# Finding the experts with one job per partition ahead of the tokens, and the second quarter's products on VectorE

## The chip, the cores and the metric

One core of a Trainium2 chip runs the kernel; seven cores are idle. The metric is the device time of one execution in microseconds (us). TensorE (PE) multiplies, VectorE (DVE), ScalarE (ACT) and GpSimd (POOL) work on elements, SyncE (SP) issues plain DMAs; GpSimd also issues the indirect ones. Each engine runs its instructions in program order; engines wait for each other through semaphores only.

## The reference, cut to what matters

A transformer block over 2 x 1024 tokens of width 256 in float32: adaptive layer norm, a chunked linear attention with 16 heads, a second adaptive layer norm, and a mixture of experts. The part around the change is the mixture:

```python
x = hidden_states.reshape(-1, H)                       # 2048 tokens x 256
routing_probs = softmax(x @ gate_w.T)                  # 16 experts
topk_w, topk_idx = top_k(routing_probs, 4); topk_w /= topk_w.sum(-1)
shared = silu_mul(x @ shared_gate_up.T, 704) @ shared_down.T
shared = shared * sigmoid(x @ shared_gate_vec.T)
for e in range(16):                                    # inner width 176
    sparse += (silu_mul(x @ w_gu[e].T, 176) @ w_d[e].T) * combine[:, e]
out = x_in + gb * (shared + sparse)
```

`silu_mul(g, u)` is silu(g) * u.

## The kernel before, in words

The tokens are 16 tiles of 128. Attention runs over the 16 tiles in a software pipeline and writes each tile's normalised rows `h` both to memory (`h_rows`) and transposed into `h2T`. Then come the stages that the change touches.

**Shared expert.** It is done in four quarters of 512 tokens. Quarter q has six blocks m = 0 to 5 of its 704 inner columns (five of 128 and a tail of 64). TensorE writes the gate half of block m to PSUM bank 2*(m%2) and the up half to the bank behind it (`shared_hidden`, L1455 to L1475); ScalarE takes silu of the first into `s_silu[m%2]` and copies the second into `s_up[m%2]` (L563, L575; for the tail L567, L579); GpSimd multiplies them into `s_hid[:, m]` (`shared_mult`, L744). Then `shared_down` and `shared_down_tail` (L1548, L1552) multiply by `ws_d` for each of the quarter's four tiles, and ScalarE scales the result into `acc` (L637). The first quarter and the first blocks of the second overlap the end of attention; quarters three and four come after the experts.

**Routing.** VectorE finds the four experts of each token. `count_tokens` on TensorE counts them; from the counts VectorE works out where each (token, choice) pair goes (L1097 to L1111): jobs are blocks of 128 rows of one expert, 79 in all (`NJ`). Then VectorE writes the list's operands: for each of the 64 (tile, choice) pairs one `row_hot` (L1117, 128x128 bf16) and one `blk_hot` (L1118, 128x79 bf16), and raises `hot_done` after each tile. TensorE's `place_tokens(t)` (L1541) multiplies the four pairs of tile t into `ROUTE_BANK`; in TensorE's order these stand between the blocks of the second quarter, and the last, for tile 15, stands ahead of the second quarter's last two down products (L1625 to L1653). After tile 15 VectorE decodes the bank into `token_of` and `choice_of` (L1122 to L1128) and raises `tokens_done`.

**Which expert a job has.** A job's expert is the number of experts whose last block ends at or before it. VectorE compares all 79 jobs with all 16 experts on a single partition (L1130, 1x1264), adds up (L1132) and takes the smaller of that and 15 (L1133). These three stand behind `tokens_done`. TensorE loads the expert of a job from `job_expert` with `load_expert`.

**Jobs.** GpSimd gathers the 128 rows of a job from `h_rows` by `token_of` (L772) and scatters its result to `y_rows` by `choice_of` (L777), in the order gather 0 to 6, then from gather 7 on one scatter behind each gather. TensorE's step s (`job_step`) holds x (transpose of job s, L1595), g (gate and up product of job s-1, L1602), h (transpose of the product of job s-2, L1613) and y (down product of job s-3, L1620). Behind the jobs come quarters three and four, and VectorE adds up the rows.

## Time and profile before

| | us |
|---|---|
| median of 3 timed runs | 510.49 (509.56 to 510.69) |
| the profiled execution's own time | 509.9 |
| its span, first to last instruction | 508.1 |
| busy: TensorE / VectorE / ScalarE / GpSimd | 480.8 / 294.2 / 208.7 / 322.6 |

The difference between the profiled execution's time and its span, 1.8 us, lies around the instructions. Starts in all views are counted from the start of the span. A line number such as L772 is that of the source line that made the instruction. The granted TensorE clock is 0.9 or more of full speed in every slice of the page after the first three.

### The profile page before, as it was taken

The page shows a single profiled execution, that of the slowest core. Times are in us where ns is not written, and L with a number is a line of the kernel's source. Part 1 is how long each engine was busy: PE and PEld are TensorE (multiplying, and loading weights), DVE is VectorE, ACT ScalarE, POOL GpSimd, SP SyncE. Part 2 cuts the span into 40 slices and gives each one's busy share as a digit, 9 for nine tenths or more (in the row PEclk, how much of TensorE's full clock was granted, in tenths as well). Part 3 has the DMA queues.
Part 4 walks back from the last instruction along what each step waited for, and adds up shares of the span by engine and source line. Part 5 has one row for each costly group of instructions (what it writes and reads, how often), then busy time and mean ns, then how long its engine had stood idle before and what let it go on. Part 6 is the DMA issues. An engine that isn't in the chain of part 4 may idle for free.

```text
span 508.1 us, 9664 instructions
## 1 busy us (share of the span) xinstructions
PE 480.8 (95%) x2774; PEld 314.2 (62%) x2774; DVE 294.2 (58%) x830; ACT 208.7 (41%) x550; POOL 322.6 (63%) x326
## 2 busy tenths in 40 slices
PE   5889999999998998998799999999999999999996
PEld 4255656666655544746477777777777776645645
DVE  1479998888898433999222222222222222289996
ACT  2355566665654344123433334433334333324030
POOL 2327999888877562042677777777777777665130
PEclk9989999999999999999999999999999999999999
DMA  9959100000000004700233333333333334339901
GB/s 277 363 161 388 36 13 12 23 12 22 11 14 21 12 21 96 137 8 0 84 99 101 102 105 104 105 105 104 104 104 100 99 102 103 97 110 350 306 32 63
DMA packets 36506, 52.11 MB, mean 103 GB/s; under 512 B 6557, under 2 KB 29997, under 8 KB 36335
## 3 DMA queue, kind: packets, MB, share of 16 engines
q1 hardware_dynamic: 27759, 28.96, 18.4%
q0 software_dynamic: 7584, 20.72, 13.1%
q10 hardware_dynamic: 1120, 1.87, 1.1%
q8 instruction: 26, 0.43, 0.3%
q14 instruction: 17, 0.14, 0.1%
HBM read 36.98 MB, written 14.56 MB: 101 GB/s over the span
## 4 chain that ended last, share of the span: by engine, by line
PE 74%; DVE 11%; issue 5%; POOL 4%; DMA 3%; SPq 2%; ACT 1%; DVEq 0%; POOLq 0%
PE score_bank L1602 17%; PE score_bank L1471 11%; PE o_bank L1620 6%; PE y_bank L1620 6%; PE x_bank L1272 4%; DVE row_hot L1117 4%; PE v_bank L1286 3%; PE score_bank L1595 3%; PE score_bank L1315 2%; PE y_bank L1403 2%; PE o_bank L1338 2%; DVE blk_hot L1118 2%; DMA xg<-h_rows,token_of 2%; PE x_bank L1613 2%; PE v_bank L1613 2%
## 5 line engine op out<-in xcount | busy, mean ns | idle before, releaser
L1145 DVE TENSOR_TENSOR hid<-sg,score_bank 128x176 f32<-128x176 f32 x79 | 26.7, 338 | 147.8 <-ACT sg L628 147.8
L1602 PE MATMUL score_bank<-w_gu,xeT 128*128 x316 | 106.6, 460 | 0.0
L772 POOL DMA_INDIRECT xg<-h_rows,token_of x79 | 77.8, 984 | 33.3 <-issue 22.9
L777 POOL DMA_INDIRECT y_rows<-ys,choice_of x79 | 78.2, 989 | 30.0 <-issue 20.1
L1471 PE MATMUL score_bank<-h2T,ws_gu 128*128 128x512 f32 x160 | 72.5, 597 | 1.7 <-issue 1.7
L744 POOL TENSOR_TENSOR s_hid<-s_silu,s_up 128x512 f32<-128x512 f32 (+1 forms) x24 | 35.4, 1484 | 55.1 <-ACT s_up L575 19.7
L1602 PEld LDWEIGHTS score_bank<-w_gu,xeT 128*128 128x128 f32 x316 | 53.8, 190 | 16.8
L711 POOL TENSOR_TENSOR rms<-ss_eps,half_neg 128x16 f32<-128x16 f32 x16 | 46.6, 2910 | 13.1 <-DVE ss_eps L930 12.9
L1471 PEld LDWEIGHTS score_bank<-h2T,ws_gu 128*128 128x128 f32 x160 | 29.3, 190 | 33.1 <-issue 32.9
L628 ACT ACTIVATE sg<-score_bank 128x176 f32<-128x176 f32 x79 | 25.1, 318 | 56.4 <-PE score_bank L1602 56.4
L1620 PE MATMUL o_bank<-w_d,hidT 88*128 x160 | 41.2, 379 | 0.0
L1620 PE MATMUL y_bank<-w_d,hidT 88*128 x156 | 40.1, 379 | 0.0
L891 DVE TENSOR_TENSOR probs_all<-score_bank,decay_t 128x512 f32<-128x512 f32 x64 | 39.6, 680 | 0.0
L1595 PE MATMUL score_bank<-ident,xg 128*128 128x128 f32 x158 | 30.7, 275 | 4.1 <-DMA xg<-h_rows,token_of 4.1
L1272 PE MATMUL x_bank<-w_qk,hT 128*128 128x512 f32 x64 | 32.7, 636 | 0.6 <-DMA w_qk<-in_Wk 0.6
L693 POOL TENSOR_TENSOR rope_b<-qk,rope_t 128x256 f32<-128x256 f32 x16 | 18.3, 1143 | 22.3 <-ACT qk L483 15.0
L624 ACT COPY xeT<-score_bank 128x256 f32<-128x256 f32 x79 | 29.7, 376 | 4.3 <-PE score_bank L1595 3.5
L1595 PEld LDWEIGHTS score_bank<-ident,xg 128*128 128x128 f32 x158 | 21.4, 141 | 14.4 <-DMA xg<-h_rows,token_of 6.2
L1286 PE MATMUL v_bank<-w_vg,hT 128*128 128x512 f32 x64 | 30.2, 594 | 0.0
L1620 PEld LDWEIGHTS o_bank<-w_d,hidT 88*128 88x128 f32 x160 | 27.2, 190 | 2.3
L632 ACT COPY ys<-y_bank 128x256 f32<-128x256 f32 x39 | 14.5, 373 | 33.3 <-PE y_bank L1620 33.3
L632 ACT COPY ys<-o_bank 128x256 f32<-128x256 f32 x40 | 14.9, 373 | 31.7 <-PE o_bank L1620 31.7
(196 smaller groups left out, 881.6 us busy)
## 6 DMA issues: line engine op xcount, KB each, us to landing
w_gu<-y_rows SPq DMA_DIRECT2D x16, 512.0 KB, 6.3
w_gu<-in_expert_gu SPq DMA_DIRECT2D x1, 5632.0 KB
w_d<-in_expert_d SPq DMA_DIRECT2D x1, 2816.0 KB
h_rows<-h SPq DMA_DIRECT2D x16, 128.0 KB, 1.7
out_rows<-result SPq DMA_DIRECT2D x16, 128.0 KB, 1.7
x_all<-in_x SPq DMA_DIRECT2D x2, 640.0 KB, 8.2
ws_gu<-in_shared_gu SPq DMA_DIRECT2D x2, 640.0 KB, 7.2
xg<-h_rows,token_of POOLq DMA_INDIRECT x79, 2.8
```

What stands on the lines that cost most here:

```text
L624: act.copy(xeT[u % 2][:, :, :], bank[u % 2][:, 0:D].rearrange("p (k t) -> p k t", k=KC)).then_inc(xeT_done, 1)
L711: pool.tensor_tensor(rms[k % B][:, :], ss_eps[k % B][:, :], half_neg[:, :], ALU.pow).then_inc(rms_done, 1)
L744: pool.tensor_tensor(s_hid[:, m, 0:n], s_silu[m % 2][:, 0:n], s_up[m % 2][:, 0:n], ALU.mult).then_inc(s_hid_done, 1)
L772: pool.indirect_dma_start(xg[s % 4][:, :], None, h2_rows, bass.IndirectOffsetOnAxis(ap=token_of[:, s:s + 1], axis=0)).then_inc(gathered[s ...
L777: pool.indirect_dma_start(y_rows, bass.IndirectOffsetOnAxis(ap=choice_of[:, s:s + 1], axis=0), ys[s % 4][:, :], None).then_inc(y_stored[s ...
L891: dve.tensor_tensor(probs[k % B][:, g], score_bank[g][:, :, :], decay_t[:, g, :, :], ALU.mult).then_inc(probs_done, 1)
L1272: last = pe.matmul(x_bank[:, :], hT[k % B][:, c, :], w_qk[:, c, :], start=(c == 0), stop=(c == KC - 1))
L1286: last = pe.matmul(v_bank[:, :], hT[k % B][:, c, :], w_vg[:, c, :], start=(c == 0), stop=(c == KC - 1))
L1471: last = pe.matmul(bank[2 * (m % 2) + g], ws_gu[:, k, g, m * P:(m + 1) * P], h2T[:, k, q * 512:(q + 1) * 512], start=(k == 0), stop=(k == ...
L1595: last = pe.transpose(bank[u % 2][:, k * P:(k + 1) * P], xg[u][:, k * P:(k + 1) * P], ident[:, :])
L1602: last = pe.matmul(bank[2 + (u + 1) % 2][:, 0:2 * I_E], xeT[(u + 1) % 2][:, k, :], w_gu_flat[:, bass.ds(e * (KC * 2 * I_E) + k * 2 * I_E, ...
L1620: last = pe.matmul(bank[6 + (u + 1) % 2][:, 0:D], hidT[(u + 1) % 2][:, h, :], w_d_flat[:, bass.ds(e * (2 * D) + h * D, D)], start=(h == 0) ...
```

## The change

In the second quarter, blocks 0 to 4, ScalarE copies the up half no longer: VectorE multiplies `s_silu` by the up half straight out of its PSUM bank. For block 5, the tail, ScalarE still copies and VectorE multiplies two SBUF operands. VectorE does the six products between the list's operands: blocks 0 and 1 behind tile 3, block 2 behind tile 5, 3 behind 8, 4 behind 11 and 5 behind 12. GpSimd does none of them. TensorE's up half of blocks 2 to 4 waits for the product that read its bank.

Job experts: the comparison puts one job on each partition (128x16, against `token_id`, the partition's number), a reduce makes one number per partition, both right behind the list and ahead of the wait for `tokens_ready`. TensorE transposes that column into one row of `ROUTE_BANK`'s second 128 columns between the second quarter's third and fourth down product, once `token_of` is written; VectorE takes the smaller of that row and 15.

```diff
--- before.py
+++ after.py
@@ -55,11 +55,17 @@
 GROUP = P // RW
 GROUPS = NT // GROUP
 CODE_BITS = 14
+PRODUCTS_BEHIND = {3: (0, 1), 5: (2,), 8: (3,), 11: (4,), 12: (5,)}
 
 
 def routed(tiles):
 
     return tiles // GROUP + (tiles - 1) // GROUP if tiles > 0 else 0
+
+
+def up_copies(block):
+
+    return block - max(0, min(block, 2 * SM - 1) - SM)
 
 
 def at_least(eng, semaphore, value):
@@ -236,8 +242,8 @@
         blk_hot = rt("blk_hot", [P, NT, TOPK, NJ], BF16)
         scratch = rt("scratch", [P, NJ * E])
         placed = scratch[:, 0:NQ * E].rearrange("p (q e) -> p q e", e=E)
-        job_ge = scratch[0:1, :].rearrange("p (j e) -> p j e", e=E)
-        job_sum = rt("job_sum", [1, NJ])
+        job_ge = rt("job_ge", [P, E])
+        job_sum = rt("job_sum", [P, 1])
         slot_val = rt("slot_val", [P, NJ])
         slot_code = rt("slot_code", [P, NJ], I32)
         slot_tile = rt("slot_tile", [P, NJ], I32)
@@ -289,6 +295,7 @@
         gap_done, exp_done, gate_th_done = sem("gap_done"), sem("exp_done"), sem("gate_th_done")
         iota_done, before_done, route, counts_ready, masks_done = sem("iota_done"), sem("before_done"), sem("route"), sem("counts_ready"), sem("masks_done")
         top_done, index_done, choice_done, onehot_done = sem("top_done"), sem("index_done"), sem("choice_done"), sem("onehot_done")
+        job_sum_done, job_row_ready = sem("job_sum_done"), sem("job_row_ready")
         hot_done, tokens_ready, tokens_done, experts_done = sem("hot_done"), sem("tokens_ready"), sem("tokens_done"), sem("experts_done")
         gates_done = sem("gates_done")
         s_gu_ready, s_silu_done, s_up_done, s_hid_done, s_y_ready, s_y_done = (sem("s_gu_ready"), sem("s_silu_done"), sem("s_up_done"), sem("s_hid_done"),
@@ -318,6 +325,7 @@
         w_gu_flat = w_gu[:, :, :, :].rearrange("p e k n -> p (e k n)")
         w_d_flat = w_d[:, :, :, :].rearrange("p e c n -> p (e c n)")
         ROUTE_BANK, COUNT_BANK = bank[4], bank[5]
+        JOB_ROW = ROUTE_BANK[0:1, P:2 * P]
         DOWN_BANKS = ((6, 7, 4, 6), (6, 7, 5, 6), (6, 7, 4, 5))
 
         def mod_bank(i):
@@ -637,17 +645,15 @@
                 act.activation(acc[:, n, :], down_bank(q, t), ACT.Copy, scale=shared_gate[:, n:n + 1]).then_inc(s_y_done, 1)
 
             silu_shared(1, 0)
-            copy_shared(1, 0)
             act.wait_ge(logits_done, 2 * GROUPS)
             act.activation(shared_th[:, :], logits[:, :, E], ACT.Tanh, scale=0.5).then_inc(gate_th_done, 1)
             silu_shared(1, 1)
-            copy_shared(1, 1)
             act.wait_ge(gates_done, 1)
             for t in range(SHARED_T):
                 keep_shared(0, t)
             for m in range(2, SM):
                 silu_shared(1, m)
-                copy_shared(1, m)
+            copy_shared(1, SF)
             act.wait_ge(gap_done, 1)
             act.activation(weight_e[:, :, :], gap[:, :, :], ACT.Exp).then_inc(exp_done, 1)
             for t in range(SHARED_T):
@@ -739,7 +745,7 @@
                 if m == 0:
                     at_least(pool, s_y_ready, q * SHARED_T)
                 pool.wait_ge(s_silu_done, q * SM + m + 1)
-                pool.wait_ge(s_up_done, q * SM + m + 1)
+                pool.wait_ge(s_up_done, up_copies(q * SM + m + 1))
                 n = 4 * P if m < SF else 2 * P
                 pool.tensor_tensor(s_hid[:, m, 0:n], s_silu[m % 2][:, 0:n], s_up[m % 2][:, 0:n], ALU.mult).then_inc(s_hid_done, 1)
 
@@ -763,10 +769,6 @@
                 decay_keys(s - 2)
                 mult_fill(s - 4, 2)
                 rms_norm(s - 3)
-
-            for q in range(1, EARLY):
-                for m in range(SM):
-                    shared_mult(q, m)
 
             def gather_job(s):
                 pool.indirect_dma_start(xg[s % 4][:, :], None, h2_rows,
@@ -1110,6 +1112,18 @@
             dve.tensor_copy(slot_blk[:, :], slot_blk_i[:, :])
             link(dve.tensor_copy(slot_row[:, :], slot_row_i[:, :]))
 
+            def shared_product(m):
+                i = SM + m
+                dve.wait_ge(s_silu_done, i + 1)
+                if m == 0:
+                    dve.wait_ge(s_y_ready, SHARED_T)
+                if m < SF:
+                    dve.wait_ge(s_gu_ready, 2 * i + 2)
+                    dve.tensor_tensor(s_hid[:, m, :], s_silu[m % 2][:, :], bank[2 * (m % 2) + 1], ALU.mult).then_inc(s_hid_done, 1)
+                else:
+                    dve.wait_ge(s_up_done, up_copies(i + 1))
+                    dve.tensor_tensor(s_hid[:, m, 0:2 * P], s_silu[m % 2][:, 0:2 * P], s_up[m % 2][:, 0:2 * P], ALU.mult).then_inc(s_hid_done, 1)
+
 
             for t in range(NT):
                 for k in range(TOPK):
@@ -1117,6 +1131,12 @@
                     dve.tensor_scalar(row_hot[:, t, k, :], iota_b[:, :], slot_row[:, q:q + 1], row_value[:, 0:1], ALU.is_equal, ALU.mult)
                     last = dve.tensor_scalar(blk_hot[:, t, k, :], iota_b[:, 0:NJ], slot_blk[:, q:q + 1], 2.0 ** (1 + q), ALU.is_equal, ALU.mult)
                 last.then_inc(hot_done, 1)
+                for m in PRODUCTS_BEHIND.get(t, ()):
+                    shared_product(m)
+
+
+            link(dve.tensor_scalar(job_ge[:, :], block_end[:, :], token_id[:, 0:1], None, ALU.is_le))
+            dve.tensor_reduce(job_sum[:, :], job_ge[:, :], AX.X, ALU.add).then_inc(job_sum_done, 1)
 
             dve.wait_ge(tokens_ready, 1)
             link(dve.tensor_copy(slot_val[:, :], ROUTE_BANK[:, 0:NJ]))
@@ -1127,10 +1147,8 @@
             link(dve.scalar_tensor_tensor(slot_empty[:, :], slot_val[:, :], 0.0, empty_row[:, :], ALU.is_equal, ALU.mult))
             dve.tensor_tensor(choice_of[:, :], slot_code[:, :], slot_empty[:, :], ALU.add).then_inc(tokens_done, 1)
 
-            link(dve.tensor_tensor(job_ge[:, :, :], block_end[0:1, :].unsqueeze(1).to_broadcast([1, NJ, E]),
-                                   iota_f[0:1, 0:NJ].unsqueeze(2).to_broadcast([1, NJ, E]), ALU.is_le))
-            link(dve.tensor_reduce(job_sum[:, :], job_ge[:, :, :], AX.X, ALU.add))
-            dve.tensor_scalar(job_expert[:, :], job_sum[:, :], float(E - 1), None, ALU.min).then_inc(experts_done, 1)
+            dve.wait_ge(job_row_ready, 1)
+            dve.tensor_scalar(job_expert[:, :], JOB_ROW[:, 0:NJ], float(E - 1), None, ALU.min).then_inc(experts_done, 1)
 
             dve.wait_ge(exp_done, 1)
             link(dve.tensor_reduce(weight_sum[:, :], weight_e[:, :, :], AX.X, ALU.add))
@@ -1464,9 +1482,14 @@
                         last.then_inc(s_gu_ready, 2)
                     return
                 for g in halves:
-                    at_least(pe, s_silu_done if g == 0 else s_up_done, i - 1)
+                    if g == 0:
+                        at_least(pe, s_silu_done, i - 1)
+                    else:
+                        at_least(pe, s_up_done, up_copies(i - 1))
+                        if q == 1 and m >= 2:
+                            pe.wait_ge(s_hid_done, i - 1)
                     if m == 1:
-                        at_least(pe, s_up_done, i - 1)
+                        at_least(pe, s_up_done, up_copies(i - 1))
                     for k in range(KC):
                         last = pe.matmul(bank[2 * (m % 2) + g], ws_gu[:, k, g, m * P:(m + 1) * P], h2T[:, k, q * 512:(q + 1) * 512],
                                          start=(k == 0), stop=(k == KC - 1))
@@ -1645,9 +1668,13 @@
                 shared_down_tail(1, t)
             for t in range(13, NT):
                 place_tokens(t)
-            for t in range(2, SHARED_T):
-                y_bank_free(1, t)
-                shared_down(1, t)
+            y_bank_free(1, 2)
+            shared_down(1, 2)
+            pe.wait_ge(tokens_done, 1)
+            pe.wait_ge(job_sum_done, 1)
+            pe.transpose(JOB_ROW, job_sum[:, 0:1], ident[:, :]).then_inc(job_row_ready, 1)
+            y_bank_free(1, 3)
+            shared_down(1, 3)
             for t in range(2, SHARED_T):
                 shared_down_tail(1, t)
             pe.wait_ge(tokens_done, 2)
```

## Rows read from the trace of the kernel before

**Rows 1.** The page's chain of waits by engine: shares of the span.

```profile
PE 74%; DVE 11%; issue 5%; POOL 4%; DMA 3%; SPq 2%; ACT 1%; DVEq 0%; POOLq 0%
```

**Rows 2.** Chain that ended last, in order of time: start us, duration us, what.

```profile
237.29 0.34 PE x_bank L1541 x4
...
239.49 2.14 POOL xg L772
...
241.94 0.96 POOL xg L772
...
243.20 4.90 DMA xg<-h_rows,token_of
```

**Rows 3.** Timeline, VectorE's list: start us, duration us, engine, line, operation [idle before <-releaser].

```profile
207.63 0.31 DVE L1117 TENSOR_SCALAR row_hot<-iota_b,slot_row,row_value 128x128 bf16<-128x128 bf16 x1
...
214.35 0.31 DVE L1117 TENSOR_SCALAR row_hot<-iota_b,slot_row,row_value 128x128 bf16<-128x128 bf16 x1
...
236.78 0.30 DVE L1117 TENSOR_SCALAR row_hot<-iota_b,slot_row,row_value 128x128 bf16<-128x128 bf16 x1
```

**Rows 4.** Timeline, both engines at the first two products.

```profile
214.70 2.54 POOL L744 TENSOR_TENSOR s_hid<-s_silu,s_up 128x512 f32<-128x512 f32 x2 [19.13 <-PE o_bank L1552]
...
214.72 1.34 DVE L1117 TENSOR_SCALAR row_hot<-iota_b,slot_row,row_value 128x128 bf16<-128x128 bf16 x1
...
217.20 0.30 DVE L1117 TENSOR_SCALAR row_hot<-iota_b,slot_row,row_value 128x128 bf16<-128x128 bf16 x1
```

**Rows 5.** Timeline, VectorE in the attention stage, for the price of a product.

```profile
109.05 2.48 DVE L891 TENSOR_TENSOR probs_all<-score_bank,decay_t 128x512 f32<-128x512 f32 x4
...
111.44 0.08 DVE L995 MATCH_VALUE_LOAD top_i<-top,logits 128x8 f32 x1
...
116.69 0.42 DVE L939 TENSOR_TENSOR o_n<-o_g,rms 128x256 f32<-128x256 f32 x1
```

**Rows 6.** Timeline, TensorE: block 2 of the second quarter, tiles 11 and 14, last tail.

```profile
214.51 3.70 PE L1471 MATMUL score_bank<-h2T,ws_gu 128*128 128x512 f32 x8
...
230.92 0.31 PE L1541 MATMUL x_bank<-blk_hot,row_hot 128*128 128x79 bf16 x4 [1.25 <-DVE blk_hot L1118]
...
236.42 0.48 PE L1541 MATMUL x_bank<-blk_hot,row_hot 128*128 128x79 bf16 x8
...
242.27 0.38 PE L1552 MATMUL o_bank<-ws_d,s_hid 64*128 64x256 f32 x1
```

**Rows 7.** Timeline, VectorE behind the list.

```profile
237.66 0.24 DVE L1122 COPY slot_val<-x_bank 128x79 f32<-128x79 f32 x1 [0.42 <-PE x_bank L1541]
...
238.67 0.23 DVE L1127 SCALAR_TENSOR_TENSOR slot_empty<-slot_val,empty_row 128x79 f32<-128x79 f32 x1
...
238.94 0.24 DVE L1128 TENSOR_TENSOR choice_of<-slot_code,slot_empty 128x79 int32<-128x79 int32 x1
...
239.10 1.46 DVE L1130 TENSOR_TENSOR scratch<-block_end,iota_f 1x1264 f32<-1x1264 f32 x1
```

**Rows 8.** Timeline, job stage: GpSimd's first scatter, an early gather, the last gather.

```profile
253.16 1.01 POOL L777 DMA_INDIRECT y_rows<-ys,choice_of  x1 [1.26 <-ACT ys L632]
...
254.47 0.98 POOL L772 DMA_INDIRECT xg<-h_rows,token_of  x1 [0.30 <-issue]
...
434.47 0.97 POOL L772 DMA_INDIRECT xg<-h_rows,token_of  x1 [0.30 <-issue]
```

**Rows 9.** Timeline, TensorE in the job stage: start of the third job and two later.

```profile
248.15 0.44 PE L1595 MATMUL score_bank<-ident,xg 128*128 128x128 f32 x2 [1.80 <-DMA xg<-h_rows,token_of]
...
252.31 0.38 PE L1595 MATMUL score_bank<-ident,xg 128*128 128x128 f32 x2
...
254.80 0.38 PE L1595 MATMUL score_bank<-ident,xg 128*128 128x128 f32 x2
```

**Rows 10.** Landing of the gather issued at 241.94 us, from its source line's view.

```profile
DMA to landing us min/median/max: 2.7/2.7/2.7
```

**Rows 11.** DMA queues between 246 and 247 us: packets, MB, share of 16 engines.

```profile
q8 instruction: 1, 0.02, 6.0%
```

## The prediction

> **What bounds the kernel now.** I read the page's chain of waits first: three quarters of the span lie on TensorE and a ninth on VectorE [rows 1]. The chain in order of time then shows where VectorE has its share: between the routing counts and the jobs, the chain does not follow TensorE but VectorE's list of row_hot and blk_hot, the last place_tokens at 237.29, the first gather at 239.49 and the third gather at 243.20 [rows 2]. From there it is TensorE's jobs. So the change sits on the path, and what it is worth is read between 207 and 254 us.
>
> The list is 64 pairs. Its first 18 need 214.35 - 207.63 = 6.72 us, 0.3733 us a pair. At that rate pair 64 would start 63 x 0.3733 = 23.52 us after the first; it starts 29.15 us after [rows 3]. So 5.63 us are stalls. The timeline of both engines shows what they are: the pair at 214.72 lasts until 217.20 instead of 0.37 us, and GpSimd's products of the second quarter run from 214.70 to 217.24 [rows 4]. VectorE stands still while GpSimd multiplies.
>
> Behind the list, the stage is bound by GpSimd more than by TensorE. Gathers go from 254.47 to 434.47 in 70 steps of 2.571 us without a gap but the 0.30 us of issue [rows 8], while TensorE repeats in 2.49 us [rows 9]. Both hang on the first jobs, so a shift of the first jobs shifts all the rest, quarters three and four included.
>
> **The change part by part.**
>
> *GpSimd's six products leave.* The list gets its 5.63 us back. ScalarE's five copies go as well; ScalarE waits for TensorE there, so that is worth nothing.
>
> *Six products on VectorE.* The nearest row is the attention's multiplication of a PSUM bank, 128x512 f32: four in 2.39 us start to next start, 0.60 each [rows 5]. Each was busy for 0.68 us, so neighbours overlap by 0.08. The tail, 128x256 from two SBUF operands, is priced by L939, 0.42 us busy and so 0.34 to the next start [rows 5]. Sum 5 x 0.60 + 0.34 = 3.34 us. With GpSimd idle nothing stands against them.
>
> *The wait before the first product.* It needs the four down products of the first quarter, as its buffer is reused. GpSimd's first product waited for them until 214.70 [rows 4]. VectorE has done 16 pairs at 207.63 + 16 x 0.3733 = 213.60, so it stands for 1.10 us, with the rest of the list and nothing else behind it. The other five find their operands ready: block 2 is reached at 213.60 + 1.10 + 2 x 0.60 + 8 x 0.3733 = 218.9 (TensorE ends it at 214.51 + 3.70 = 218.2 [rows 6]), blocks 3 to 5 later than they were multiplied before. TensorE's new waits want block 0 by half of block 2, 216.4 (ready 215.4) and the others with over 3 us to spare: nothing.
>
> The list so ends 5.63 - 3.34 - 1.10 = 1.19 us earlier. Eleven semaphore waits are added to VectorE, whose price no row shows. From below it is 0; from above each of the six products could expose the 0.30 us that GpSimd's queue shows between any two gathers [rows 8], 1.8 us. VectorE's linked operations are nearer: 238.67 to 238.94 is 0.27 us for an operation of 0.23 [rows 7]. I take 0.1 in all: 1.1 us earlier.
>
> *Can TensorE follow?* place_tokens(11) waited 1.25 us for the list, to 230.92; from there to the end of tile 14 TensorE worked without a gap, 236.90 - 230.92 = 5.98 us [rows 6]. In the new order it must wait for block 4's product, which starts at 207.63 + 48 x 0.3733 + 1.10 + 4 x 0.60 = 229.05 and ends near 229.7. TensorE then reaches tile 15 at 235.75 and the list's last pair starts at 236.78 - 1.19 = 235.6, which with the old 0.51 us to its place_tokens gives 236.1. VectorE binds, TensorE is 0.35 us behind. A loss of more than that in TensorE would eat the gain.
>
> *Comparison and reduce ahead of the tokens.* VectorE idled 0.42 us ahead of L1122 [rows 7]. Two linked small operations at 0.27 us are 0.54 at most; of 16 elements each they should be about 0.2. Cost 0 to 0.12; I take 0.
>
> *The 1x1264 comparison and its reduce leave.* They stand behind tokens_done, so on VectorE they cost nothing. But the first gather lasted 2.14 us, and the next one 0.96 [rows 2]. The comparison ran from 239.10 to 240.56 [rows 7]; from its end one normal gather leads to 240.56 + 0.96 = 241.52, and the first gather ended at 241.63. The comparison reads two SBUF operands, as GpSimd's products do, and the gather reads its row numbers from SBUF. I take it that the gather stood still behind the comparison, and count 2.14 - 0.96 = 1.18 us. From below it is 0, if the 2.14 is what a first gather takes.
>
> The Trainium skill's page "SBUF — State Buffer" (Who interferes with whom) speaks on both sides. A VectorE instruction with two SBUF inputs blocks a GpSimd instruction that reads SBUF, for its whole length; by that the 1.18 us come back. The same section reports that tensor_tensor did not stall a GpSimd DMA in a probe, since writing descriptors needs the write side only; by that they would not, and the sum would be the first rival's. The same page of the Trainium skill lets the blocked one go about 115 ns behind the end of the other, and this trace agrees with 241.63 - 241.52 = 0.11 us.
>
> *The transpose on TensorE.* One float32 matmul and its waits, about 0.3 us, in front of the last down product. TensorE was free at 242.27 + 0.38 = 242.65 [rows 6]; now 242.65 - 1.1 + 0.3 = 241.85. The first gather's rows land 2.7 us after issue by the row of the second gather [rows 10], so at about 239.49 - 1.1 + 2.7 = 241.1. TensorE is then late by 0.7 us for job 0, with no loss: the third gather decides. The expert number is ready around 239.6, before that. VectorE waits for the transposed row with only the weights' three small operations behind it, wanted much later.
>
> *The third gather.* It is issued at 243.20 and its rows are there 4.90 us later, where the second gather needed 2.7 [rows 2, 10]; TensorE stood 1.80 us for it [rows 9]. One 16 KB instruction fetch held one of the 16 DMA engines for 0.96 us in that stretch (6.0% of 16 us) [rows 11]. TensorE's few added instructions move the fetch little against the jobs, so I assume that it meets the gather again. The third gather moves with GpSimd's queue: 1.1 + 1.18 = 2.28 us.
>
> **Sum.** 1.1 + 1.2 = 2.3 us off. The profiled execution's 509.9 would be 507.6. The timed median lies 0.6 us above it, so 510.5 - 2.3 = 508.2 us.
>
> **The rivals.**
>
> *The first gather is simply long (chance 0.24).* No lock, the list alone gives: 1.1 us off, 509.4 us. For it: no other gather ran beside such a comparison, so nothing tells the lock from a slow first one but the fit. Against it: the end fits the comparison's end to 0.11 us. The probe that the Trainium skill reports on "SBUF — State Buffer" (above) speaks for this rival.
>
> *The third gather lands in time as well (0.22).* If fetch and gather miss each other, up to TensorE's 1.80 us of standing comes back [rows 9]: 2.3 + 1.8 = 4.1 at most; ScalarE's copies of the tail's tiles and its table load lie in the way, so about 3.3 us off, 507.2 us. For it: everything on GpSimd moves 2.3 us and on TensorE 0.8 us at that place. Against it: gathers follow each other without pause, so a fetch always meets one.
>
> *VectorE's hand-overs cost (0.05).* Each product stands behind two or three semaphores. If each exposes 0.30 us as GpSimd's queue does [rows 8], the six cost 3.34 + 1.8 + 1.10 = 6.24 against 5.63 us: the list ends 0.6 us later, and with the first gather still long, the time is 511.1 us. It decides from (5.63 - 1.10) / 6 = 0.76 us a product with its wait. Against it: VectorE's own linked operations show 0.04 us.
>
> *The gain is made and taken back (0.07).* GpSimd's queue starts earlier, but a landing later in the fill is delayed as the third was, and the first scatter, which waited 1.26 us for its row [rows 8], stays near 253.16: 510.2 us.
>
> **How the numbers follow.** The forecast has 0.42, with a range of its own of 507.5 to 508.9. Outward, the range goes to 4 us off on one side (506.6) and to 0.6 us off on the other (509.9); less than 2 in 10 is left out. About 0.2%, or 1 us, is what a measurement of this kernel can tell from no change. The first rival's 1.1 lies on that line, so half of it counts as faster: 0.42 + 0.12 + 0.22 = 0.76 faster; 0.12 + 0.06 = 0.18 the same; 0.06 slower.
>
> **What would show it.** Right: row_hot stays at 0.31 us in all 64; six new multiplications of 0.68 and 0.42 us; the first behind tile 3 waits about 1.1 us; the last pair starts near 235.6; the first gather starts near 238.4 and lasts about 0.96 us; the third job's transpose starts near 245.9. A first gather of 2.14 us says the first rival. A third transpose near 244.9 says the second. A list that ends behind 237.2 says the third. The prediction is wrong altogether if TensorE reaches tile 15 after the list, or if the job stage is not shifted as a whole.

## The result and the profile after

The changed kernel takes 507.32 us, median of 22 runs (505.23 to 510.06); the kernel before 510.01 us, median of 22 runs (507.64 to 511.69). The ratio is 0.996 with a 95% interval of 0.9946 to 0.9974, so 2.0 us less (1.3 to 2.8 us); the two medians lie 2.7 us apart. The forecast was 508.2 us, with 2.3 us off.

The execution that was profiled took 505.71 us, with a span of 503.8 us: 4.2 us below the profiled one of before. That is twice the measured gain, and the experiments show where the rest comes from.

Lines of the changed kernel's page: span, chain by engine [rows 1], and from the costliest groups the multiplication of the jobs on VectorE and the gathers. Columns of a group: line, engine, operation, output<-input, count | busy us, mean ns of one | idle us ahead of it <-releaser.

```profile
span 503.8 us, 9660 instructions
...
PE 77%; DVE 9%; issue 4%; POOL 4%; DMA 3%; SPq 2%; ACT 1%; DVEq 0%; POOLq 0%; ACTq 0%
...
L1163 DVE TENSOR_TENSOR hid<-sg,score_bank 128x176 f32<-128x176 f32 x79 | 26.7, 338 | 146.7 <-ACT sg L636 146.7
...
L774 POOL DMA_INDIRECT xg<-h_rows,token_of x79 | 76.7, 972 | 66.5 <-DVE choice_of L1148 42.7
```

VectorE's share of the chain fell from 11% to 9%, and GpSimd now has a single long idle time ahead of its first gather: it has nothing to do while the second quarter is multiplied.

Timeline of the changed kernel, VectorE: the list's first pair, the first two products, block 2's product, the list's last pair, the new comparison and reduce, the decoding's first and last operation [rows 3, 7].

```profile
207.48 0.31 DVE L1131 TENSOR_SCALAR row_hot<-iota_b,slot_row,row_value 128x128 bf16<-128x128 bf16 x1
...
214.56 1.28 DVE L1122 TENSOR_TENSOR s_hid<-s_silu,score_bank 128x512 f32<-128x512 f32 x2 [1.02 <-issue]
...
218.75 0.68 DVE L1122 TENSOR_TENSOR s_hid<-s_silu,score_bank 128x512 f32<-128x512 f32 x1
...
235.43 0.30 DVE L1131 TENSOR_SCALAR row_hot<-iota_b,slot_row,row_value 128x128 bf16<-128x128 bf16 x1
...
235.80 0.22 DVE L1138 TENSOR_SCALAR job_ge<-block_end,token_id 128x16 f32<-128x16 f32 x1
...
236.06 0.17 DVE L1139 TENSOR_REDUCE job_sum<-job_ge 128x1 f32<-128x16 f32 x1
...
236.31 0.24 DVE L1142 COPY slot_val<-x_bank 128x79 f32<-128x79 f32 x1
...
237.59 0.24 DVE L1148 TENSOR_TENSOR choice_of<-slot_code,slot_empty 128x79 int32<-128x79 int32 x1
```

From the first pair to the last it is 235.43 - 207.48 = 27.95 us instead of 29.15. The first two products stand 1.02 us for the down products of the first quarter. A product takes 0.60 us to the next start, as L891 did [rows 5]. The comparison and the reduce fit into the time in which VectorE was idle: the decoding starts 0.88 us behind the last row_hot, in both kernels.

Timeline of the changed kernel, TensorE: place_tokens of tile 11, of tile 15, the transposed column of experts, the transposes of job 0 and of job 2 [rows 6, 9].

```profile
229.64 0.33 PE L1564 MATMUL x_bank<-blk_hot,row_hot 128*128 128x79 bf16 x4 [1.09 <-DVE s_hid L1122]
...
235.95 0.33 PE L1564 MATMUL x_bank<-blk_hot,row_hot 128*128 128x79 bf16 x4 [0.33 <-DVE blk_hot L1132]
...
238.34 0.27 PE L1675 MATMUL x_bank<-ident,job_sum 128*1 128x128 f32 x1
...
241.34 0.44 PE L1618 MATMUL score_bank<-ident,xg 128*128 128x128 f32 x2
...
243.96 0.38 PE L1618 MATMUL score_bank<-ident,xg 128*128 128x128 f32 x2
```

Timeline of the changed kernel, GpSimd: the first three gathers, the first scatter, the last gather [rows 2, 8].

```profile
238.14 1.21 POOL L774 DMA_INDIRECT xg<-h_rows,token_of  x1 [42.71 <-DVE choice_of L1148]
...
239.65 0.96 POOL L774 DMA_INDIRECT xg<-h_rows,token_of  x1 [0.30 <-issue]
...
240.92 0.95 POOL L774 DMA_INDIRECT xg<-h_rows,token_of  x1 [0.30 <-issue]
...
249.06 1.01 POOL L779 DMA_INDIRECT y_rows<-ys,choice_of  x1 [0.94 <-ACT ys L640]
...
430.25 0.97 POOL L774 DMA_INDIRECT xg<-h_rows,token_of  x1 [0.30 <-issue]
```

The first gather lasts 1.21 us instead of 2.14. The third gather is issued at 240.92 and TensorE takes it at 243.96, without a wait. From the first scatter to the last gather it is 181.2 us, as before (181.3): the job stage moved as a whole.

### The profile page after: what moved, and what is told of

It is laid out like the page before. It is cut to its first block, busy times and chain, and to the rows that moved or that the text cites. A ratio compares the mean times of both kernels' runs of the same rounds, so it can differ in the third digit from the quotient of the medians.

```text
span 503.8 us, 9660 instructions
## 1 busy us (share of the span) xinstructions
PE 480.0 (95%) x2775; PEld 315.0 (63%) x2775; DVE 289.6 (57%) x836; ACT 205.4 (41%) x545; POOL 314.3 (62%) x320
## 4 chain that ended last, share of the span: by engine, by line
PE 77%; DVE 9%; issue 4%; POOL 4%; DMA 3%; SPq 2%; ACT 1%; DVEq 0%; POOLq 0%; ACTq 0%
PE score_bank L1625 18%; PE score_bank L1494 11%; PE o_bank L1643 7%; PE y_bank L1643 6%; PE x_bank L1290 4%; PE score_bank L1618 3%; PE v_bank L1304 3%; PE score_bank L1333 3%; PE y_bank L1421 2%; DVE row_hot L1131 2%; PE o_bank L1356 2%; PE x_bank L1636 2%; DVE blk_hot L1132 2%; PE v_bank L1636 2%; PE o_bank L1362 1%
## 5 line engine op out<-in xcount | busy, mean ns | idle before, releaser
L774 POOL DMA_INDIRECT xg<-h_rows,token_of x79 | 76.7, 972 | 66.5 <-DVE choice_of L1148 42.7
L750 POOL TENSOR_TENSOR s_hid<-s_silu,s_up 128x512 f32<-128x512 f32 (+1 forms) x18 | 28.3, 1580 | 26.3 <-ACT s_up L583 12.5
L893 DVE TENSOR_TENSOR probs_all<-score_bank,decay_t 128x512 f32<-128x512 f32 x64 | 39.6, 680 | 0.0
L1643 PEld LDWEIGHTS y_bank<-w_d,hidT 88*128 88x128 f32 x156 | 26.5, 190 | 2.1
```

What stands on the lines that cost most here:

```text
L750: pool.tensor_tensor(s_hid[:, m, 0:n], s_silu[m % 2][:, 0:n], s_up[m % 2][:, 0:n], ALU.mult).then_inc(s_hid_done, 1)
L774: pool.indirect_dma_start(xg[s % 4][:, :], None, h2_rows, bass.IndirectOffsetOnAxis(ap=token_of[:, s:s + 1], axis=0)).then_inc(gathered[s ...
L893: dve.tensor_tensor(probs[k % B][:, g], score_bank[g][:, :, :], decay_t[:, g, :, :], ALU.mult).then_inc(probs_done, 1)
L1643: last = pe.matmul(bank[6 + (u + 1) % 2][:, 0:D], hidT[(u + 1) % 2][:, h, :], w_d_flat[:, bass.ds(e * (2 * D) + h * D, D)], start=(h == 0) ...
```

## The experiments

Executions can be compared only from a common point, for the list does not start at the same time in all of them (below). So this table counts each profiled execution from the start of the list's first row_hot. "Third job" is TensorE's transpose of job 2; columns in us.

| kernel | last pair | choice_of | first gather lasts | third gather issued | third job | first scatter | end of span |
|---|---|---|---|---|---|---|---|
| before | 29.15 | 31.31 | 2.14 | 35.57 | 40.52 | 45.53 | 300.5 |
| before again | 29.15 | 31.32 | 2.14 | 35.58 | 39.10 | 45.24 | 300.2 |
| before, 10 spare waits | 29.12 | 31.28 | 2.14 | 35.55 | 38.59 | 43.69 | 298.4 |
| the same, timed | 29.15 | 31.31 | 2.14 | 35.58 | 40.41 | 45.42 | 300.7 |
| before, 128 spare waits | 29.13 | 31.29 | 2.14 | 35.56 | 38.53 | 43.64 | 298.7 |
| experts only | 29.15 | 31.31 | 1.21 | 34.64 | 37.68 | 42.65 | 297.6 |
| products only | 27.96 | 30.11 | 2.14 | 34.37 | 37.38 | 42.48 | 297.4 |
| changed | 27.95 | 30.11 | 1.21 | 33.44 | 36.48 | 41.58 | 296.3 |
| changed again | 27.96 | 30.11 | 1.21 | 33.44 | 36.48 | 41.55 | 296.8 |
| changed, 10 spare waits | 27.95 | 30.12 | 1.21 | 33.45 | 36.49 | 41.55 | 296.4 |
| changed, two operands | 27.96 | 30.12 | 2.14 | 34.38 | 37.32 | 42.42 | 297.3 |
| changed, one operand | 27.95 | 30.12 | 1.21 | 33.44 | 36.48 | 41.55 | 296.4 |
| products behind tile 4 | 27.38 | 29.55 | 1.21 | 32.88 | 37.72 | 42.73 | 297.5 |
| products behind tiles 4 and 6 | 27.03 | 29.20 | 1.21 | 32.53 | 35.57 | 40.87 | 296.1 |

My theory when I began: the list gives 1.2 us, the lock (the gather held until the comparison ends) between the wide comparison and the first gather about 0.9, and the profiled pair differs by 4.2 us because one gather came late in the profiled execution of before. The rivals: the first gather was long by itself, and the whole 4.2 us belongs to the change.

**Experts only** (the kernel before with the second half of the change)

```diff
+link(dve.tensor_scalar(job_ge[:, :], block_end[:, :], token_id[:, 0:1], None, ALU.is_le))
+dve.tensor_reduce(job_sum[:, :], job_ge[:, :], AX.X, ALU.add).then_inc(job_sum_done, 1)
 dve.wait_ge(tokens_ready, 1)
...
-link(dve.tensor_tensor(job_ge[:, :, :], ...))     # 1x1264
-link(dve.tensor_reduce(job_sum[:, :], job_ge[:, :, :], AX.X, ALU.add))
```

> The kernel before with only the job-expert part of the change: one job per partition ahead of the tokens, transposed by TensorE. Theory (the wide comparison held the first gather): the list ends as before near 237.2 us, the first gather falls from 2.14 to about 1.2 us, the gathers behind it start about 0.9 us earlier, and the time falls by 0.9 us, or by up to 2.8 if the third gather's rows come in 2.8 instead of 4.9 us. Rival (a first gather is long by itself): it stays at 2.1 us and the time does not move.

Its first gather in the timeline of GpSimd:

```profile
239.62 1.21 POOL L774 DMA_INDIRECT xg<-h_rows,token_of  x1 [8.06 <-DVE choice_of L1133]
```

1.21 us, and the gathers behind it 0.93 us earlier, with the list as it was. A first gather long by itself is out. At the first scatter it is 1.0 us less than in the executions of before whose first jobs were on time (42.65 against 43.69 and 43.64). Timed: 0.9981 (0.9961 to 1.0002), 1.0 us less, which cannot quite be told from nothing.

**Products only** (the kernel before with the first half of the change; the wide comparison stays behind tokens_done)

```diff
-            for q in range(1, EARLY):
-                for m in range(SM):
-                    shared_mult(q, m)
...
+                for m in PRODUCTS_BEHIND.get(t, ()):
+                    shared_product(m)
```

> The kernel before with only the product part: six products on VectorE between the list's operands. Theory: the list's last pair starts 1.2 us earlier and no row_hot is over 0.4 us; the first gather starts 1.2 us earlier and still lasts 2.1 us, as the 1x1264 comparison is behind tokens_done again; time 1.2 us less than before. Rival (a first gather is long by its own nature only when it waits for nothing else): it lasts 1.2 us here too, and the time is 2.1 us less.

Timelines of VectorE and of GpSimd, the list's last pair and the first gather:

```profile
235.51 0.30 DVE L1129 TENSOR_SCALAR row_hot<-iota_b,slot_row,row_value 128x128 bf16<-128x128 bf16 x1
```

```profile
238.21 2.14 POOL L772 DMA_INDIRECT xg<-h_rows,token_of  x1 [42.70 <-DVE choice_of L1143]
```

The list is 1.19 us shorter and the first gather takes 2.14 us again. Theory as expected in the trace; timed, 0.9992 (0.9972 to 1.0013) does not tell 1.2 us from nothing. In the table the two halves add up: 1.19 + 0.93 = 2.12, and the changed kernel issues its third gather 35.57 - 33.44 = 2.13 us earlier.

**Two operands, one operand** (the changed kernel with an operation behind choice_of whose result nobody uses)

```diff
 dve.tensor_tensor(choice_of[:, :], ...).then_inc(tokens_done, 1)
+dve.tensor_tensor(scratch[0:1, :], block_end[0:1, :] ..., iota_f[0:1, 0:NJ] ..., ALU.is_le)   # first run, 1x1264
+dve.tensor_reduce(unused_sum[:, :], scratch[0:1, 0:NQ * E] ..., AX.X, ALU.add)                # second run, 1x1024
```

> The changed kernel with the old 1x1264 comparison (two SBUF operands) put back behind choice_of; its result is used by nothing. Theory (lock of two SBUF operands): the first gather lasts about 2.1 us again instead of 1.21, and the second starts 0.9 us later. Rival (what held it was something else that went): it stays at 1.2 us.

> The changed kernel with a reduction of 1x1024 (one SBUF operand, some 1.2 us) put behind choice_of instead; its result is used by nothing. Theory (it takes two SBUF operands to hold a gather): the first gather stays at about 1.2 us. Rival (any long VectorE work beside it, or the semaphore traffic, holds a gather): it grows to about 2 us as with the comparison.

Timeline with two operands, VectorE and GpSimd:

```profile
237.51 1.45 DVE L1151 TENSOR_TENSOR scratch<-block_end,iota_f 1x1264 f32<-1x1264 f32 x1
...
237.91 2.14 POOL L775 DMA_INDIRECT xg<-h_rows,token_of  x1 [42.71 <-DVE choice_of L1149]
```

Timeline with one operand:

```profile
240.73 1.20 DVE L1152 TENSOR_REDUCE unused_sum<-scratch 1x64 f32<-1x1024 f32 x1
...
241.12 1.21 POOL L776 DMA_INDIRECT xg<-h_rows,token_of  x1 [42.73 <-DVE choice_of L1150]
```

Beside the comparison the gather takes 2.14 us, beside the reduction 1.21, though the reduction still has 0.8 us to go when the gather starts. The two operations differ in more than the number of operands: one compares, the other adds up. The job stage of the changed kernel separates that. There the same kind of operation, TENSOR_TENSOR, reads one operand from SBUF and the other from PSUM; in its timeline one starts 0.03 us ahead of a gather, which takes its usual 0.97 us:

```profile
324.87 0.34 DVE L1163 TENSOR_TENSOR hid<-sg,score_bank 128x176 f32<-128x176 f32 x1 [1.82 <-ACT sg L636]
324.90 0.97 POOL L774 DMA_INDIRECT xg<-h_rows,token_of  x1 [0.30 <-issue]
```

So it is the second SBUF operand that holds a gather. The comparison ends at 237.51 + 1.45 = 238.96, the gather at 240.05: 1.09 us later. An undisturbed first gather takes 1.21, so the held one, if its own work is the same, had done at least 0.12 us of its work before it stood still; how soon it went on behind the comparison can't be read from this. The Trainium skill's page "SBUF — State Buffer" (Who interferes with whom) has the rule that a VectorE instruction with two SBUF inputs and a GpSimd instruction that reads SBUF block each other. The trace agrees, and for a gather too, with 2.14 against 1.21 us. The same section reports that tensor_tensor did not stall a DMA in a probe; for an indirect DMA of this kernel, the measurement says otherwise.

Timed, the kernel with two operands has a ratio to before of 0.9989 (0.9968 to 1.0010), the one with one operand 0.9971 (0.9948 to 0.9994). The 0.9 us between the two can be read only in the table, at the end of the span too (297.3 against 296.4).

**The kernel before, again, and moved against the instruction fetch**

```diff
 @block.tensor
 def _(pe):
+    for _ in range(10):          # 128 in the third run
+        pe.wait_ge(iota_done, 1)
```

> The kernel before, profiled once more. Theory (the third gather's 4.90 us in the first profile was one execution's bad luck): its rows come 2.8 us after issue, TensorE's third transpose starts about 1.8 us earlier against the first gather than before, and the span from the list's first pair to the first scatter is 43.6 us instead of 45.5. Rival (it belongs to this program's order): it is 4.9 and 45.5 us again.

> The kernel before with ten waits on an already reached semaphore at TensorE's start, so that TensorE's 16 KB instruction fetch comes ten instructions earlier in the jobs, on the third gather's packets. Theory (a fetch holds one DMA engine for 1 us and so the gather it meets): the third gather's rows come about 1 us late. Rival (a fetch costs a gather nothing by itself): they come 2.8 us after issue.

> The kernel before with 128 such waits, half a fetch, so that no fetch falls into the first jobs. Theory (the fetch made the third gather late in most executions): the third gather needs 2.8 us and the time is 1.8 us below the kernel before. Rival (the late gather was rare): the third gather needs 2.8 us, but the time is that of the kernel before within 0.2%.

> The kernel before with ten spare waits at TensorE's start, now timed. Theory (in the kernel before the instruction fetch makes a gather of the first jobs late in most executions, and ten instructions take it off): median 508.0 us, 1.5 to 2 us below the kernel before. Rival (it is late in few): the same as the kernel before within 1 us.

The profiled execution of before had a late third gather. Its second execution had none: TensorE takes the third job at 246.65 without a wait, but 0.5 us late, since the four gate and up matmuls ahead of it, those of the first job, lasted 1.90 us. Timeline of TensorE in it, around the second and third transpose:

```profile
244.69 0.44 PE L1595 MATMUL score_bank<-ident,xg 128*128 128x128 f32 x2 [0.75 <-DMA xg<-h_rows,token_of]
244.96 1.90 PE L1602 MATMUL score_bank<-w_gu,xeT 128*128 x4
246.65 0.63 PE L1595 MATMUL score_bank<-ident,xg 128*128 128x128 f32 x2
247.08 2.32 PE L1602 MATMUL score_bank<-w_gu,xeT 128*128 x4
```

Windows view of the same stretch (us, busy time of PE, PEld, DVE, ACT, POOL with counts, granted clock, DMA share, GB/s):

```profile
245.50:249.00 3.50, 3.50 (x9) 2.09 (x8) 0.34 (x1) 2.01 (x4) 2.75 (x3) 0.52 0.43 110
```

The granted clock is 0.52 there, the lower level, 1.2 GHz, after TensorE had stood twice for rows, for 0.96 and 0.75 us, as it does in the other executions of before too. What made the clock fall in this one is open. The matmuls that last 1.90 and 2.32 us here last 1.35 elsewhere, and the first scatter is 1.6 us late by it. So two different things delay the first jobs of the kernel before. With ten spare waits the gathers were on time in one execution and late in the next. Timeline of TensorE in the timed kernel with ten waits:

```profile
248.51 0.44 PE L1598 MATMUL score_bank<-ident,xg 128*128 128x128 f32 x2 [1.69 <-DMA xg<-h_rows,token_of]
```

The waits hardly moved the fetch: counted from the first pair it starts at 37.8 and 38.3 us in these two executions and at 38.3 and 38.4 in the two of before. So my expectation for ten waits failed on both sides: no late gather where I wanted one, and, timed, 0.9993 (0.9969 to 1.0017) instead of 1.5 to 2 us less. 128 waits moved the fetch by 12 us, to 26.2 us behind the first pair and ahead of all gathers, and the gathers were on time; but the waits themselves start TensorE late (its first product at 8.12 us instead of 4.81) and the list 2.3 us late. Timed, the ratio was 1.0026 (1.0002 to 1.005), 1.3 us above before, where 2.3 us would be due. That leaves 1.0 us for gathers that were not late, within an uncertainty of 1.2 us, and does not decide between the two sides of the expectation. How often a gather is late is open.

What the late gathers share can be read from the DMA view in steps of 0.1 us: when the one 16 KB packet of the instruction queue (the fetch) starts, counted from the issue of the third gather. In the three executions with a late third gather (before, ten waits timed, and products behind tile 4 below) that is 2.7 to 2.9 us. Where the third job was on time it is 2.1 to 2.4 (ten waits, products only, changed, one operand), 2.6 to 2.7 (tiles 4 and 6) or 3.6 to 3.7 (experts only). In the other four (128 waits, changed again, changed with ten waits, two operands) the fetch starts 2.5 us or more ahead of the issue, and the gather is on time. A gather's rows land 2.7 to 2.8 us after issue [rows 10], so the fetch seems to hurt where it gets onto an engine just ahead of the gather's last packets. The profile of before has a second such case: the gather issued at 298.22 us landed 4.7 us after issue, with a fetch 2.7 us behind the issue. Its landing, and the DMA view of 300.9 to 301.0 us:

```profile
DMA to landing us min/median/max: 4.7/4.7/4.7
...
q8 instruction: 1, 0.02, 61.3%
```

In all fourteen executions together the traces give the landing of 1545 gathers and scatters. 38 of them took over 4.0 us, and every one of the 38 had a fetch start 1.4 to 2.8 us behind its issue; 88 others had one there too and took less. So no transfer was this late without a fetch, and most fetches in that place make none this late. Against a sharp rule stands before again: its fetch starts 2.7 to 2.8 us behind the issue as well, and its third gather landed in time:

```profile
DMA to landing us min/median/max: 2.8/2.8/2.8
```

No run moved the fetch alone by tenths of a microsecond, so that the fetch makes the third gather late is well supported by the traces, but not shown by an experiment.

**The changed kernel, again, and with spare waits**

> The changed kernel, profiled once more. Theory (the list gives 1.15 us and the lock 0.93 in each execution, whatever the fetch does): the list's last pair starts 27.95 us behind its first, the first gather lasts 1.21 us, and from the first pair to the first scatter it is 41.6 us if no gather is late and up to 43.7 if one is.

> The changed kernel with ten spare waits at TensorE's start. Theory (a fetch 3 us behind the third gather's issue makes it late, one 2.4 us behind does not, and both kernels are hit in some executions): median 0 to 1 us below the changed kernel's 507.3. Rival (the fetch plays no part in the medians): 507.3 within 0.5 us.

In the table both have the numbers of the changed kernel to 0.04 us up to the first scatter. With ten waits: 506.42 us, ratio to before 0.9944 (0.9922 to 0.9967), which overlaps the changed kernel's interval. It does not tell the theory from its rival. None of the five executions with the changed kernel's order on TensorE (changed, again, ten waits, one and two operands) had a late gather; of five with the order of before (before, again, ten waits twice, 128 waits), two had, and a third lost its time to the clock. In three of the five with the changed order the fetch started ahead of the third gather's issue, at 30 to 31 us behind the first pair instead of 35.7 to 35.8 as in the other two; why it comes at two different times in the same program is open. The two kernels with half of the change, one execution each, were on time. That is too few for a proof; and the next kernel, the changed one with its first products a tile later, had a late gather.

**Products behind tile 4; behind tiles 4 and 6**

```diff
-PRODUCTS_BEHIND = {3: (0, 1), 5: (2,), 8: (3,), 11: (4,), 12: (5,)}
+PRODUCTS_BEHIND = {4: (0, 1), 5: (2,), 8: (3,), 11: (4,), 12: (5,)}   # first run
+PRODUCTS_BEHIND = {4: (0, 1), 6: (2,), 8: (3,), 11: (4,), 12: (5,)}   # second run
```

> The changed kernel with the first two products behind tile 4 instead of 3. VectorE then reaches them at about 215.0 us and waits no longer for the first quarter's down products (1.02 us in the changed kernel's trace). Theory (the list binds up to tile 15, TensorE close behind): the last pair starts 1.0 us earlier and the first gather as well, time 1.0 us below the changed kernel. Rival (TensorE, 0.3 us behind, binds then): the list ends 1.0 us earlier, the first gather starts only 0.3 us earlier.

> The changed kernel with blocks 0 and 1 behind tile 4 and block 2 behind tile 6, so that VectorE waits neither for the first quarter's down products (1.02 us) nor for block 2 (0.45 us when that alone was moved). Theory (VectorE's list binds up to the first gather): from the list's first pair to choice_of 29.1 us instead of 30.1, and the time 1.0 us below the changed kernel where the gathers are on time in both. Rival (TensorE binds up to tile 15): 29.5 us.

Timeline of VectorE in the first: blocks 0 and 1, block 2, the last pair.

```profile
214.87 1.28 DVE L1122 TENSOR_TENSOR s_hid<-s_silu,score_bank 128x512 f32<-128x512 f32 x2
...
218.10 0.69 DVE L1122 TENSOR_TENSOR s_hid<-s_silu,score_bank 128x512 f32<-128x512 f32 x1 [0.45 <-PE score_bank L1494]
...
234.78 0.32 DVE L1131 TENSOR_SCALAR row_hot<-iota_b,slot_row,row_value 128x128 bf16<-128x128 bf16 x1
```

The wait of 1.02 us is gone, but VectorE comes to block 2 before TensorE has ended it and stands 0.45 us there: the list is 0.57 us shorter, not 1.0. I had not worked out when block 2 would be ready for an earlier VectorE. And in this execution the third gather was late. Timeline of TensorE, and the DMA view of 243.0 to 243.1 us in this kernel:

```profile
245.12 0.44 PE L1618 MATMUL score_bank<-ident,xg 128*128 128x128 f32 x2 [1.63 <-DMA xg<-h_rows,token_of]
```

```profile
q8 instruction: 1, 0.02, 58.5%
```

The same line for the changed kernel, 243.2 to 243.3 us, where the third gather was issued 0.6 us later than here:

```profile
q8 instruction: 1, 0.02, 66.8%
```

Timeline of VectorE with tiles 4 and 6: first pair, blocks 0 and 1, block 2, last pair, choice_of.

```profile
210.15 0.31 DVE L1131 TENSOR_SCALAR row_hot<-iota_b,slot_row,row_value 128x128 bf16<-128x128 bf16 x1
...
217.62 1.27 DVE L1122 TENSOR_TENSOR s_hid<-s_silu,score_bank 128x512 f32<-128x512 f32 x2
...
221.80 0.68 DVE L1122 TENSOR_TENSOR s_hid<-s_silu,score_bank 128x512 f32<-128x512 f32 x1
...
237.18 0.31 DVE L1131 TENSOR_SCALAR row_hot<-iota_b,slot_row,row_value 128x128 bf16<-128x128 bf16 x1
...
239.35 0.24 DVE L1148 TENSOR_TENSOR choice_of<-slot_code,slot_empty 128x79 int32<-128x79 int32 x1
```

239.35 - 210.15 = 29.20 us to choice_of, against 30.11 in the changed kernel: no product waits, and TensorE still does not bind. Up to the first scatter 0.7 us of the 0.9 are left; at the end of the span, 0.2 to 0.7. The ratios to before are 0.9962 (0.9939 to 0.9985) for the first and 0.9951 (0.9928 to 0.9975) for the second, median 506.74 us. The second is the best order by its trace; its time is below the kernel before and cannot be told from the changed kernel's.

## Why the prediction was right, and where not

**The list.** 5.63 us of stalls returned, 3.34 us of products, 1.10 us of waiting, net 1.19 us: 1.20 in the trace (29.15 to 27.95). The products alone gave 1.19. The 0.1 us that I set aside for eleven waits was not needed.

**TensorE's room.** Tile 11 was forecast to wait for block 4's product until about 229.7 (229.64), tile 15 to be placed at 236.1 (235.95, in an execution whose list started 0.15 us earlier), with VectorE ahead of TensorE as the bound: tile 15's place_tokens waited 0.33 us for blk_hot. The transpose of the experts cost less than the 0.3 us assumed: from place_tokens of tile 15 to the end of the last down product it was 5.36 us before (237.29 to 242.65) and job 0 could start 5.39 us behind it now.

**The first gather: right mechanism, term too large.** I counted 2.14 - 0.96 = 1.18 us for the lock, the later gathers' duration as the measure. The first gather takes 1.21 us with nothing in its way, so the lock was 0.93, shown by taking the comparison out, by putting it back, and by a one-operand operation in its place. The other 0.25 us belongs to the first gather itself. That was inside the bounds and not the value taken; the fit of 0.11 us was partly chance.

**The third gather: the step that failed.** I assumed that the fetch meets it in the changed kernel as it did in the profile before. It made the third gather late in no execution of the changed order: the fetch started 2.3 us behind its issue in two of them, where it had been 2.8, and ahead of the issue in the other three. My reason, that TensorE's few added instructions move the fetch little against the jobs, did not hold even for one program, whose fetch moves by 5 us against the list from one execution to the next. My rival for this case had 3.3 us off; the profiled pair shows 45.53 - 41.58 = 3.95 us at the first scatter: 1.20 + 0.93 + 1.8 for the gather. The measured ratio, though, is a gain of 2.0 us, which is near what the on-time executions of both orders give: 43.66 - 41.55 = 2.1 us at the first scatter, and 298.4 and 298.7 against 296.3 to 296.8 at the end. The two kernels' medians lie 2.7 us apart. So the 1.8 us that I carried into both kernels belong to single executions: the kernel before shows them in some executions and not in others, and if it always did, the two kernels would lie 4 us apart. How much of the 2.0 us is owed to such executions is open.

**The sum.** 2.3 us forecast, 2.0 (1.3 to 2.8) measured. That they lie so close is in part luck: the list gave 0.1 us more than I took and the lock 0.25 less, and the late gather, which I let cancel between the two kernels, stays out of the difference only as far as few executions of before have it. The time of 508.2 us is 0.9 above the measured 507.32; about half of that comes with the starting point, 510.49 from three runs where 22 runs give 510.01. The first rival (a first gather long by itself) and the third (hand-overs on VectorE) are refuted by the runs, and so is the fourth: the first scatter did move.

## What to carry to other kernels

A VectorE operation with two SBUF operands that starts just ahead of a GpSimd gather holds it up, here for 0.93 us, and with it every gather behind: put it ahead of what releases them, or spread it over the partitions to make it short. The change did both at once, so the runs do not tell what either alone gives. When a list on VectorE sets the end, an engine that multiplies beside it out of SBUF takes its time from the list; doing the six products on VectorE, five of them from PSUM, cost less here (3.34 and 1.10 us of waiting against 5.63), and the places between the operands are chosen by when each operand is ready. And a gap in one profile that depends on a DMA's landing should be read again in a second execution before it is carried into a sum.

## What the runs showed that I had not expected

The list's first pair started at 207.2 to 208.1 us in ten executions and at 209.5 to 210.5 in three others that have nothing added at TensorE's start (changed again, one operand, tiles 4 and 6). The difference is made in the first 32 us. Windows view of 16 to 24 us, changed kernel, and its second execution; the third number from the end is the granted clock:

```profile
16.00:24.00 8.00, 6.61 (x21) 2.72 (x21) 3.51 (x10) 2.96 (x7) 3.10 (x4) 1.00 1.08 355
```

```profile
16.00:24.00 8.00, 7.12 (x19) 2.97 (x18) 1.79 (x4) 2.86 (x7) 1.62 (x3) 0.79 1.08 356
```

Its first pair:

```profile
209.50 0.31 DVE L1131 TENSOR_SCALAR row_hot<-iota_b,slot_row,row_value 128x128 bf16<-128x128 bf16 x1
```

With 0.79 of full speed granted in that window, TensorE gets through 19 matmuls there instead of 21, and the attention's first product on VectorE (L893) starts at 32.15 us instead of 30.23. The 2 us stay up to the list, and they are as much as the whole change is worth. The one-operand run and the one with tiles 4 and 6, the other two that start late, have 0.79 in this window too. It would account for part of the 5 us between the fastest and the slowest run of the same kernel, which the traces of single executions can't show, and a gain of 1 us could be read from traces counted from a common point, but not from a few timed runs.
